# Full-width products in the opening, and the mixing steps of a two-layer kernel moved

**Profile.** How to read it: one execution, slowest core, us unless ns; L and a number is a source line. 1 busy time by engine, 2 the same in 40 slices (tenths; PEclk the granted TensorE clock), 3 DMA queues, 4 the chain that set the end, 5 groups by cost and what they waited for, 6 DMA issues and landing times.

```text
span 221.9 us, 3213 instructions
## 1 busy us (share of the span) xinstructions
PE 216.5 (98%) x1209; PEld 189.2 (85%) x1209; DVE 126.3 (57%) x265; ACT 82.9 (37%) x159; POOL 61.2 (28%) x76
## 2 busy tenths in 40 slices
PE   7999999999999979999999999999999999999995
PEld 7998888888887849999888888888998998999984
DVE  4966226788734469956463023445996446436442
ACT  5996734449664630332323023443012211212110
POOL 3025122242466522107700002442362221122000
PEclk9999999999999999999999999999999999999999
DMA  6999843300000000017446000000000110110103
GB/s 170 367 408 403 213 67 57 81 0 0 3 0 0 0 0 3 0 22 123 67 83 88 2 3 0 0 0 0 4 0 0 47 50 3 46 50 0 47 0 142
DMA packets 31087, 14.14 MB, mean 64 GB/s; under 512 B 25224, under 2 KB 26056, under 8 KB 31072
## 3 DMA queue, kind: packets, MB, share of 16 engines
q1 hardware_dynamic: 30256, 13.26, 21.7%
q10 hardware_dynamic: 816, 0.69, 1.1%
HBM read 11.84 MB, written 2.10 MB: 63 GB/s over the span
## 4 chain that ended last, share of the span: by engine, by line
PE 91%; DVE 4%; ACT 3%; issue 1%; DVEq 0%
PE PS L1206 24%; PE PS L1208 23%; PE PS L1207 23%; PE PS L1221 11%; PE PS L1333 3%; PE PS L1395 2%; DVE ring L907 1%; PE PS L1245 1%; PE PS L1244 1%; ACT ring L667 1%; DVE H_hi L1033 1%; DVE PS L903 1%; PE PS L1404 1%; PE PS L1233 1%; ACT L731 1%
## 5 line engine op out<-in xcount | busy, mean ns | idle before, releaser
L903 DVE TENSOR_TENSOR PS<-PS,relu 128x512 f32<-128x512 f32 x16 | 11.2, 698 | 35.1 <-ACT relu L661 35.1
L1206 PE MATMUL PS<-H_hi,up_hi 128*128 128x512 f32 (+1 forms) x80 | 28.4, 356 | 0.2 <-DVE ring L907 0.2
L1208 PE MATMUL PS<-H_hi,up_lo 128*128 128x512 f32 (+1 forms) x80 | 27.8, 347 | 0.0
L1207 PE MATMUL PS<-H_lo,up_hi 128*128 128x512 f32 (+1 forms) x80 | 27.8, 347 | 0.0
L1221 PEld LDWEIGHTS PS<-wconv,XS 128*128 128x128 f32 x192 | 23.8, 205 | 0.8 <-issue 0.7
L1221 PE MATMUL PS<-wconv,XS 128*128 128x128 f32 x192 | 24.5, 290 | 0.0
L1206 PE MATMUL PS<-qkT_hi,H_hi 128*128 128x320 f32 x64 | 20.2, 316 | 0.1
L1208 PE MATMUL PS<-qkT_hi,H_lo 128*128 128x320 f32 x64 | 19.8, 309 | 0.0
L1207 PE MATMUL PS<-qkT_lo,H_hi 128*128 128x320 f32 x64 | 19.8, 309 | 0.0
L583 POOL TENSOR_TENSOR X<-X,rowb 128x512 f32<-128x512 f32 x8 | 10.3, 1292 | 30.8 <-PE PS L1333 30.8
L661 ACT ACTIVATE relu<-PS 128x512 f32<-128x512 f32 x16 | 9.5, 594 | 22.7 <-PE PS L1208 20.7
(11 more groups left out here) (196 smaller groups left out, 474.8 us busy)
## 6 DMA issues: line engine op xcount, KB each, us to landing
up_raw<-in_L_ffn_up_w_dram SPq DMA_DIRECT2D x2, 1024.0 KB, 8.5
dn_raw<-in_L_ffn_down_w_dram SPq DMA_DIRECT2D x2, 1024.0 KB, 13.1
out_dram<-X SPq DMA_DIRECT2D x7, 256.0 KB, 2.0
X<-in_x_dram SPq DMA_DIRECT2D x1, 1024.0 KB, 14.1
XS<-in_L_ffn_W_dram SPq DMA_DIRECT2D x16, 64.0 KB, 2.3
X<-in_x_dram SPq DMA_DIRECT2D x2, 256.0 KB, 2.8
X<-in_x_dram SPq DMA_DIRECT2D x1, 512.0 KB, 5.2
fc<-in_L_ffn_fc_w_dram SPq DMA_DIRECT2D x1, 512.0 KB, 5.6
```

The costliest lines, as they stand in the source:

```text
L903: nc.vector.tensor_tensor(U[i % 2], U[i % 2], relu[:], ALU.mult).then_inc(s_sq, 1)
L1206: nc.tensor.matmul(o, lh, rh, start=start, stop=False)
L1207: nc.tensor.matmul(o, lh, rl, start=False, stop=False)
L1208: return nc.tensor.matmul(o, ll, rh, start=False, stop=stop)
```

**Starting point.**

| what | value |
|---|---|
| median of three runs | 222.16 us |
| the profiled execution's own time | 223.64 us |
| its span | 221.9 us |
| TensorE (PE) busy | 216.5 us, 98% |
| VectorE (DVE), ScalarE (ACT), GpSimd (POOL) busy | 126.3, 82.9, 61.2 us |
| chain that ended last: TensorE, VectorE, ScalarE | 91%, 4%, 3% |
| granted TensorE clock (PEclk), all 40 slices | 9 (0.9 or more of full speed) |
| a down product (dn_hi, ring), mean of 44 | 394 ns |

**Reference program.**

```python
# layer 0: grouped conv (kernel 9, 4 groups) plus a bias per sample
h  = conv1d(x, weight, groups=4) + (c @ c_weight.T)[:, :, None] + bias[None, :, None]
shared = relu(h @ up_w)**2 @ down_w
routed = ((h @ fc1_w) @ expert_w * top2_sum(h @ gate_w)) @ fc2_w
x = x + layernorm(shared + routed, gamma, beta)
# layer 1: channel mixing with weights of each sample's own
att = softmax(mlp(c))                       # 32 samples x 8 kernels
agg_w, agg_b = einsum('bk,koi->boi', att, weight), att @ bias_k
y  = einsum('boi,bih->boh', agg_w, x) + agg_b[:, :, None]
q, k = y @ Wq.T, y @ Wk.T                   # 8 experts x 32
w  = softmax(sum(q * k) / sqrt(32))         # over the experts
x  = x + y @ W.T + b + combine(w, y @ A.T, Bm)
```

**Modification.** The first conv weights' turns, the turn of the condition rows, the condition product and the bias-row products get 128 rows or columns instead of 32 or 64, the rest filled with zeros (or with rows that nothing reads). One half-width fill-in product is added behind the turn of the condition. The bias rows of all four tiles stand behind the fourth conv; before, three stood ahead of it. VectorE takes two more phase copies of the third load, and the expert weights are loaded ahead of it. The mixing weights are split at the sixth chunk (index 5) into a buffer of their own, and the aggregated bias gets another PSUM bank. In layer 1 the mixing product of a later tile stands right behind the turn, and VectorE's part of it ahead of the finish. The core of the diff:

```diff
-        cT = sb("cT", [CD, 2, N])
+        cT = sb("cT", [CD, 4, N])
         aggb_hl = sb("aggb_hl", [2 * N, C], F32R)
...
                 return sb(name, shape, F32, early)
-            c_nat = se("c_nat", [N, CD])
-            cw_nat = se("cw_nat", [C, CD])
+            cc_nat = se("cc_nat", [P, CD])
             rows = se("rows", [2 * N, C])
...
             wc_nat = se("wc_nat", [C, CG, KT])
-            wc_pad = se("wc_pad", [C, NWIN * PH + PH - 1, C])
+            wc_pad = se("wc_pad", [P, NWIN * PH + PH - 1, C])
             gmask = se("gmask", [C, G])
...
         wk = tflat[0:96].rearrange("k (o i) -> k o i", o=C)
-        wk3 = H_hi[0:96, 0:2].rearrange("k a b -> k (a b)").rearrange("k (o i) -> k o i", o=C)
+        wk3 = lat_hi[0:96].rearrange("k a b -> k (a b)").rearrange("k (o i) -> k o i", o=C)
         fold2 = H_lo[0:2 * N, 0:2].rearrange("k a b -> k (a b)").rearrange("k (n o) -> k n o", o=C)
         agg = qk_raw[0:C].rearrange("i c a q -> i (c a q)")[:, 0:N * C].rearrange("i (o n) -> i o n", n=N)
-        fold = up_hi[0:2 * N, IC - 2:IC].rearrange("k c p q -> k (c p q)").rearrange("k (n o) -> k n o", o=C)
+        fold128 = up_hi[:, IC - 2:IC].rearrange("k c p q -> k (c p q)").rearrange("k (n o) -> k n o", o=C)
+        fold = fold128[0:2 * N]
         a_raw = tflat[:, 0:L].rearrange("p (c q) -> p c q", c=PH)
...
         s_gmask = sem("s_gmask")
+        s_ccz = sem("s_ccz")
         s_cTp = sem("s_cTp")
...
         s_rows = sem("s_rows")
+        s_foldz = sem("s_foldz")
         s_att3 = sem("s_att3")
...
-        XV = [10, 10, 8, 10]
+        XV = [10, 10, 10, 10]
...
             if T == 2:
-                return [[(xs_v, 5)], [(xs_v, 6)], [(xs_a, 3)], [(xs_a, 4)]][s]
-            return [(xs_v, 7), (xs_a, 5)] if T == TPH and s == 0 else []
+                return [[(xs_v, 5)], [(xs_v, 6)], [(xs_v, 7), (xs_a, 3)], [(xs_a, 4)]][s]
+            return [(xs_v, 8), (xs_a, 5)] if T == TPH and s == 0 else []
...
             load_x(0)
-            sp.dma_start(c_nat[:], cond_128).then_inc(ld_c, 16)
+            sp.dma_start(cc_nat[0:N], cond_128).then_inc(ld_c, 16)
             load_x(1)
+            sp.dma_start(exraw[:], L0_ffn_expert_w.rearrange("(c p) m -> p c m", p=P)).then_inc(ld_ex, 16)
             load_x(2)
             sp.dma_start(fsb[:], fside_S_0.partition_broadcast(2 * N)).then_inc(ld_fs, 16)
-            sp.dma_start(exraw[:], L0_ffn_expert_w.rearrange("(c p) m -> p c m", p=P)).then_inc(ld_ex, 16)
             sp.dma_start(fc2[:], L0_ffn_fc2_w.rearrange("(c p) l -> p c l", p=P)).then_inc(ld_fc2, 16)
...
                                     pattern=[[-1, N]], channel_multiplier=1).then_inc(s_turn2, 1)
-            nc.gpsimd.memset(nhalf[:], -0.5)
-            pool.wait_ge(xs_v, 6)
+            nc.gpsimd.memset(nhalf[:], -0.5).then_inc(s_foldz, 1)
+            pool.wait_ge(xs_v, 7)
+            pool.wait_ge(s_foldz, 1)
+            nc.gpsimd.memset(fold128[2 * N:P].bitcast(mybir.dt.uint32), 0).then_inc(s_foldz, 1)
+            pool.wait_ge(s_foldz, 2)
             nc.gpsimd.memset(gate_hl[:].bitcast(mybir.dt.uint32), 0).then_inc(s_gatez, 1)
...
                 if T % TPH == 0:
-                    pool.wait_ge(xs_v, 6 + T // TPH)
+                    pool.wait_ge(xs_v, 7 + T // TPH)
                     pool.wait_ge(xs_a, 4 + T // TPH)
...
             act.dma_start(wc_nat[:], L0_cond_weight).then_inc(ld_wc, 16)
-            act.dma_start(cw_nat[:], L0_cond_c_weight).then_inc(ld_c, 16)
+            act.dma_start(cc_nat[N:N + C], L0_cond_c_weight).then_inc(ld_c, 16)
             act.wait_ge(s_ones, 1)
...
             act.wait_ge(s_exTp, 1)
-            nc.scalar.activation(exT_hi.rearrange("p c m -> p (c m)"), M[1], ACT.Copy).then_inc(s_exTh, 1)
+            nc.scalar.activation(exT_hi.rearrange("p c m -> p (c m)"), D[1], ACT.Copy).then_inc(s_exTh, 1)
             split_H(0)
...
                 act.wait_ge(ld_wk, 48)
-                act.wait_ge(s_upp, IC)
+                act.wait_ge(s_down, 3)
                 nc.scalar.activation(wk3, wk, ACT.Copy).then_inc(s_wkh, 1)
...
                         shift_copies(3)
+                    if h == 0 and c == 5:
+                        split_wk()
+                    if h == 0 and c == IC - 1:
+                        copy_attT()
                     for g in groups_after(h, c):
                         group_split(g)
-                if h == 0:
-                    split_wk()
-                    copy_attT()
...
                     last = phase_copy(nc.vector, s, j, *XPARTS[i])
-                    if (i < 2 and q == 7) or (i == 2 and q == 3):
+                    if (i < 2 and q == 7) or (i == 2 and q in (3, 7)):
                         last.then_inc(xs_v, 1)
...
             nc.vector.memset(ones[:], 1.0).then_inc(s_ones, 1)
+            nc.vector.memset(cc_nat[N + C:P], 0.0).then_inc(s_ccz, 1)
...
             nc.vector.tensor_tensor(
-                wc_pad[:, PH - 1:PH - 1 + KT, :].rearrange("p k (g i) -> p k g i", g=G),
+                wc_pad[0:C, PH - 1:PH - 1 + KT, :].rearrange("p k (g i) -> p k g i", g=G),
                 wc_nat[:].rearrange("p i k -> p k i").unsqueeze(2).broadcast_to([C, KT, G, CG]),
...
             dve.wait_ge(s_cTp, 1)
-            nc.vector.tensor_copy(cT[:], bcast_mid(M[0][:, 0:N], 2))
+            nc.vector.tensor_copy(cT[:], bcast_mid(M[0][:, 0:N], 4))
             nc.vector.tensor_copy(cwT[:], M[0][:, N:N + C]).then_inc(s_cT, 1)
...
             dve.wait_ge(s_exTh, 1)
-            nc.vector.tensor_tensor(exT_lo.rearrange("p c m -> p (c m)"), M[1],
+            nc.vector.tensor_tensor(exT_lo.rearrange("p c m -> p (c m)"), D[1],
                                     exT_hi.rearrange("p c m -> p (c m)").bitcast(F32), ALU.subtract).then_inc(s_exT, 1)
...
                 nc.vector.tensor_tensor(wk3[32:64], wk[32:64], wk3[32:64].bitcast(F32), ALU.subtract).then_inc(s_wk, 1)
+
+            def split_attT():
                 dve.wait_ge(s_aT, 1)
...
                 dve.wait_ge(s_aggbp, 1)
-                nc.vector.tensor_copy(aggb_hl[:], M[1][0:2 * N, 0:C]).then_inc(s_aggb, 1)
+                nc.vector.tensor_copy(aggb_hl[:], U[0][0:2 * N, 0:C]).then_inc(s_aggb, 1)
                 dve.wait_ge(s_aggb, 1)
-                nc.vector.tensor_tensor(aggb_hl[N:2 * N], M[1][N:2 * N, 0:C], aggb_hl[N:2 * N].bitcast(F32),
+                nc.vector.tensor_tensor(aggb_hl[N:2 * N], U[0][N:2 * N, 0:C], aggb_hl[N:2 * N].bitcast(F32),
                                         ALU.subtract).then_inc(s_aggb, 1)
...
                 if h:
-                    split_wk()
+                    split_attT()
                     fold_aggb()
...
                         shift_copies(3)
+                    if h == 0 and c == 5:
+                        split_wk()
                     for g in groups_after(h, c):
...
             y_split(2)
-            finish(0)
             y_bias(3)
             y_split(3)
+            finish(0)
             for T in range(1, TILES - 3):
...
                 weigh(T + 1)
+                y_bias(T + 3)
+                y_split(T + 3)
                 if T < TILES - 4:
                     finish(T)
-                y_bias(T + 3)
-                y_split(T + 3)
             a, b, c, d = range(TILES - 4, TILES)
...
                     pe.wait_ge(s_R, IC)
+                    pe.wait_ge(s_aggb, 2)
                 if T == TPH + 2:
...
                     pe.wait_ge(s_rows, 1)
-                nc.tensor.matmul(conv_bank(T).rearrange("m (n p o) -> m n p o", n=SPT, p=PH), ones_r[0:2 * N, :],
-                                 fold[:, T * SPT:(T + 1) * SPT, :].unsqueeze(2).broadcast_to([2 * N, SPT, PH, C]),
+                    pe.wait_ge(s_foldz, 2)
+                nc.tensor.matmul(conv_bank(T).rearrange("m (n p o) -> m n p o", n=SPT, p=PH), ones_r[:],
+                                 fold128[:, T * SPT:(T + 1) * SPT, :].unsqueeze(2).broadcast_to([P, SPT, PH, C]),
                                  start=False, stop=True).then_inc(s_conv, 1)
...
                     for lc in range(LC):
-                        last = nc.tensor.transpose(M[1][:, mc * LAT + lc * P:mc * LAT + (lc + 1) * P],
+                        last = nc.tensor.transpose(D[1][:, mc * LAT + lc * P:mc * LAT + (lc + 1) * P],
                                                    exraw[:, lc, mc * P:(mc + 1) * P], ident[:])
...
-            def warm(n):
+            def warm(n, w=P):
                 for _ in range(n):
-                    nc.tensor.matmul(D[0][:, 0:P], ones[:], ones[:], start=True, stop=True)
+                    nc.tensor.matmul(D[0][:, 0:w], ones[:], ones[:, 0:w], start=True, stop=True)
...
                     k0 = PH - 1 + PH * a - p
-                    last = nc.tensor.transpose(M[1][:, a * P + p * C:a * P + (p + 1) * C],
-                                               wc_pad[:, k0:k0 + PH, :].rearrange("p k c -> p (k c)"),
-                                               ident[0:C, 0:C])
```

(26 more changed lines are left out.)

**Outcome.** Change in run time: -1.3%.

The changed kernel took 220.05 us, the median of four runs (219.58 to 220.35), against 222.16 us before, by now the median of four runs as well (222.03 to 223.66): a ratio of 0.987 with a 95% interval of 0.9836 to 0.9905. It is 2.1 us faster; the prediction said 3.7. The two profiled executions differ by more, 3.5 us (spans of 221.9 and 218.4 us), and that gap is the first thing to explain: the execution profiled before took 223.64 us, 1.5 us above its own median, the one after 220.35 us, 0.3 us above.

The account below looks back on a forecast made before the run. TensorE was taken to bound the kernel, busy for 98% of the span. From 222.2 us, 2.2 for the opening, 1.0 for the mixing weights and 0.5 for the mixing order were subtracted: 218.5 us, range 217.0 to 220.6.

Parts of the forecast that it names:

- an earlier rise of TensorE's clock: Opening: full-width turns let TensorE speed up before the first conv, 4.44 to nearer 2.7 us; gain 1.7, less 0.5.
- bias rows at full width: Opening: four bias rows together at full width, with the condition product and the B0 product, save about 1.0 us.
- the mixing weights: End of the first half: splitting them two chunks earlier removes TensorE's 1.2 us wait, of which 1.0 is counted.
- the mixing order: Attention stage: mixing next to the turn removes one change per tile, about 0.1 us each, six times: 0.5 us.
- the 0.2 us taken off: Mixing weights' wait: 1.0 of 1.2 us counted, since the earlier split takes VectorE and ScalarE time, pushing their chain back.

**Why the prediction was right in direction and range, and too large.**

The change gained 2.1 us (220.05 against 222.16, ratio 0.987), where 3.7 was forecast: 1.2 net for an earlier rise of TensorE's clock, 1.0 for bias rows at full width, 1.0 for the mixing weights and 0.5 for the mixing order. The main cause is the earlier split of the mixing weights, which ended TensorE's wait of 1.17 us for them and a gap of 0.3 us behind it: alone it took 1.4 us off the kernel before, runs of the quicker kind compared with each other (220.65 against 222.03 us). The rest is the changed opening: alone it measured 221.39 us, 0.6 us under those quicker runs and 1.8 under the slower ones. Against runs before that were mostly slow (12 of 16) the two look equal, with ratios of 0.9925 and 0.9918. The mixing order gave nothing: alone 0.9986, an interval from 0.9964 to 1.0008. The forecast stayed in its range partly because errors offset each other: the 1.2 us of the clock and the 0.5 of the mixing order were missing from the median, and the mixing weights gave 0.4 more than counted.

**The base of the sum was a run of the late kind.** From the median of 222.16 us the prediction subtracted 1.7 us, for a first conv that took 4.44 us in the profile. The 4.44 belongs to an execution of 223.64 us. The kernel before has two kinds of executions, 221.8 to 222.4 and 222.9 to 223.8 us (16 and 21 of 37). In an execution with the same opening, profiled at 222.22 us, TensorE reached its high level earlier, an early rise: its narrow turns took 0.97 us instead of 1.41, its first conv 2.9 us, and the product behind the bias rows began 1.5 us sooner. Three of the four runs behind the median were, by their times, of that kind, and in those there was no slow conv to mend. Compared like with like, the gain is near the forecast: the profiled executions in which the high level came late took 223.64 us before and 220.35 after, 3.3 us less.

**The wide turns as the mend for the clock, counted 1.7 less 0.5 us: wrong at the median.** The forecast had full-width turns of the conv weights bring the high level ahead of the first conv. Made narrow again in the changed kernel, they left the median at 220.16 us (four runs, two of either kind) and stretched the runs from 0.8 to 2.1 us of spread. Alone in the kernel before, wide turns gave 1.0008. In a late run they help: the first conv takes 2.93 us where it took 4.27 with narrow turns, for 1.1 us of longer turns, where 0.5 was counted; it starts 0.6 us later and ends 0.75 earlier. In an early run the first conv takes 2.9 us either way, so there is nothing to help, and the twelve turns take 1.3 to 1.5 us instead of 0.97. The Trainium skill bears on this, in "TensorE: Matmul & The Clock Gate", Part 1: it says that one kernel differs from run to run in how many products it runs at the low level, and that for modelling the ramp is under 1% of a typical span. The profiles agree: 4.44 against 2.9 us for one and the same conv, and groups 1.2 us apart, 0.5% of 222.

**The bias rows, counted 1.0 us: right in mechanism, and near in size.** Four rows in one group at full width were to save time at each change of the rows contracted over. From trace to trace the bias rows, the product behind them, B0 and the first up product went from 2.50 us (0.90, 0.43, 0.43, 0.42 and 0.32) to 1.53 (0.95, 0.23, 0.23 and 0.12). With the bias rows and B0 contracted over 64 rows again, the first of the group, the product behind it, B0 and the first up product took 0.77 us more in the trace. The Trainium skill, "TensorEngine Tiling (Array Packing)", Key Properties, says that changing the tiling mode drains TensorE, without a figure. The trace shows a cost of that kind, 0.2 us a change; that a product over 64 rows counts as another mode, and that draining is the cause, no run here shows.

**The mixing weights, counted 1.0 of a wait of 1.2 us: too small.** The step that failed was the 0.2 us taken off because splitting the weights earlier takes VectorE and ScalarE time there and pushes their chain back. It was pushed back, but its last result still came 4.6 us ahead of the products that read it. On top, a gap of 0.3 us between the two mixing products went; before, the program let the second one wait until the aggregated bias had been read out of the bank that it writes. From the down chunk to the next conv TensorE took 6.45 us instead of 7.94, and 6.44 with the split alone.

**Mixing next to the turn, counted 0.5 us: wrong.** The forecast took a long first product behind a turn (0.50 us) for a cost that is paid once a switch, from a row behind a turn over 32 rows, and counted six moves where the diff moves five mixing products. A tile's round stayed at 7.93 us against 7.94: the query product behind mixing got 0.08 us shorter, and the turn took 0.11 us until the next product began, where it had taken 0.02 ahead of the dense product.

**What stays open.** The two phase copies moved from ScalarE to VectorE were not tried alone. In two of three early profiles with sixteen copies on ScalarE the third conv waited 0.4 to 0.5 us for the last of them, in no profile with fourteen. In the early profiles the third and fourth convs took 5.5 us together with fourteen copies (one profile) and 6.0 to 6.5 with sixteen (three), so the copies are a likely source of the opening's gain in early runs; but the bias rows between those convs and the order of the loads changed as well, and no run parts them. Nor were the added fill-in product and the wider condition product tried by themselves.

**What to carry to other kernels.**

Look at the profiled execution's own time beside the median before a row of it enters a sum: 1.5 us of 222 said that this opening was not the usual one, and a second profile of the same opening gave the answer. When a kernel's times fall into two groups, compare group with group: a median that shifts between them made a part worth 0.6 us against one group and 1.8 against the other look as large as one worth 1.4. Where a busy TensorE switches between products over 64 and over 128 rows, try filling the rows: here that saved 0.2 us at each change, while reordering products that were already full-width saved nothing. A wait on TensorE for work of other engines was worth its full length here, because the work could move into a stretch where its neighbours' results were read microseconds later.

**What the runs showed of the hardware that was not expected.**

The mean granted clock reads 1.0 in six of the eight profiles and 0.998 in two, and every slice of every page shows 0.9 or more, also where a pass takes 0.24 us (3.35 us for fourteen) instead of 0.11 to 0.12: in these profiles the low level of the opening shows only in the durations.

The rise comes at different places in executions of one kernel. With narrow turns it came in or before the turns (0.97 us for twelve) or not until inside the first conv (4.27 to 4.44 us). With wide turns it came either early in the turns (1.32 and 1.53 us for twelve) or at their end (2.45 and 2.56 us), in all four profiles ahead of the first conv. Wide turns did not make the early rise certain; they made the late one less late.
